# Sums in pieces, a longer warm-up, one more split pair in layer 2, and two pairs of layer 1 in exchanged places

## What was changed

The ninth pair of layer 2 (index 8) goes from U to V. In layer 1 the second and the third pair change kinds (V, P becomes P, V). Both sums are made in two pieces: the first tiles of a block (three for layers 0 and 1, two for layer 2) are summed into a seventeenth column, and the remaining tiles together with that column give the sum; all pieces are made just before layer 2 of some tile: the first pieces at the third and fourth tile of a block, the last pieces at the first tile of the next block or after the last tile. The warm-up in front of the first tile has 34 matmuls and not 24, and 10 more of the same kind stand behind the first layer 0. ScalarE writes the direct output of layer 0 one head earlier.

```diff
...
-KINDS = {1: "UVPPUPVPVP", 0: "UUUU", 2: "UUVUPUVPUP"}
+KINDS = {1: "UPVPUPVPVP", 0: "UUUU", 2: "UUVUPUVPVP"}
 ORDER = (1, 0, 2)
...
 SPLIT_SLOTS = 4
 GATHERS_AFTER = {1: (0, 1, 0, 0, 8), 2: (2, 2, 2)}
+GATHERS_EARLY = (20, 10, 9)
 GATHERS_OF_TILE = (10, 10, 11, 8)
-GATHERS_EARLY = (20, 10, 9)
 D2_AFTER = 6
...
 X1_AFTER = 2
 TRANSPOSES_AFTER = 1
-ADD_01_AFTER = 7
+TILES_IN_PART_01 = 3
+TILES_IN_PART_2 = 2
 DEFER = 2
...
 CPL = CHUNKS // LOADS
 TWICE = 2
-TOGETHER = TPB
-D0_AFTER = 5
+D0_AFTER = 4
 AHEAD = 2
-WARM_UP = 24
+WARM_UP = 34
+FILL_UP = 10
 GATHER_GROUPS = (12, 12, 8, 7)
...
         w0a, w0b = (whole[:, slot].rearrange("p a n -> p (a n)")[:, 0:CHUNKS0 * UNITS]
                     .rearrange("p (c s) -> p c s", s=UNITS) for slot in range(2))
-        direct01 = sb("direct01", [P, P, DIM])
-        direct2 = sb("direct2", [P, P, DIM])
+        direct01 = sb("direct01", [P, P, DIM + 1])
+        direct2 = sb("direct2", [P, P, DIM + 1])
...
             def out_layer2(t):
                 act.wait_ge(s_used, before(t, 2, PAIRS))
-                if t.first % TOGETHER == 0:
-                    wait(act, s_sum2, t.visits(TOGETHER))
+                if t.first % TPB == 0:
+                    wait(act, s_part2, t.blocks())
+                elif t.first % TPB == TILES_IN_PART_2:
+                    wait(act, s_sum2, t.blocks())
                 relu_by_sample(direct2, t, z_of(t, 2)[:], bias[:, 2:3]).then_inc(s_d2, 1)
...
                                x0_bank[nxt.first % 2][0:FIELDS, :]).then_inc(s_xt, 1)
+            def wait_direct01(t):
+                if t.first % TPB == 0:
+                    wait(act, s_part01, t.blocks())
+                elif t.first % TPB == TILES_IN_PART_01:
+                    wait(act, s_sum01, t.blocks())
             def out_layer1(t):
...
                 relu(x2_bank[0:HALF, :], zz[0:HALF, :], bias[0:HALF, 1:2]).then_inc(s_x2, 1)
                 relu(x2_bank[HALF:P, :], zz[0:HALF, :], bias[0:HALF, 1:2]).then_inc(s_x2, 1)
-                if t.first % TOGETHER == 0:
-                    wait(act, s_sum01, t.visits(TOGETHER))
+                wait_direct01(t)
                 relu_by_sample(direct01[HALF:P], t, zz[HALF:P, :], bias[HALF:P, 1:2]).then_inc(s_d01, 1)
...
             def next_direct(t):
                 nxt = t.plus(1)
-                if nxt.first % TOGETHER == 0:
-                    wait(act, s_sum01, nxt.visits(TOGETHER))
+                wait_direct01(nxt)
                 relu_by_sample(direct01[0:HALF], nxt, z_of(t, 0)[HALF:P, :], bias[HALF:P, 0:1]).then_inc(s_d01, 1)
...
                                         ALU.subtract).then_inc(s_rest_v, 1)
-            def layer12(t, layer, xk, between):
+            def layer12(t, layer, xk):
...
                     if KINDS[layer][j] == "V":
                         later.append(j)
-                    if j in between:
-                        between[j]()
                     while later and (later[0] <= j - DEFER or j == PAIRS - 1 or
...
                         rest_of((t, layer, later.pop(0)))
-            def add_dims(out, direct, t, done):
+            def add_tiles(direct, tiles, done):
+                nc.vector.tensor_reduce(direct[:, :, DIM], direct[:, :, 0:tiles * DPT], AX_X, ALU.add).then_inc(done, 1)
+            def add_rest(out, direct, tiles, t, part, done):
                 b = t.blocks()
                 cols = out[:, b * P:(b + 1) * P] if t.turn is None else out[:, bass.ds(b * P, P)]
-                nc.vector.tensor_reduce(cols, direct[:], AX_X, ALU.add).then_inc(done, 1)
-            def add_layer2(t):
+                dve.wait_ge(part, t.blocks(1, 1))
+                nc.vector.tensor_reduce(cols, direct[:, :, tiles * DPT:], AX_X, ALU.add).then_inc(done, 1)
+            def add_rest_of_block(t):
+                dve.wait_ge(s_d01, t.count(2, 2))
+                add_rest(sum01, direct01, TILES_IN_PART_01, t, s_part01, s_sum01)
                 dve.wait_ge(s_d2, t.count(1, 1))
-                add_dims(sum2, direct2, t, s_sum2)
-            def add_layers01(t):
-                dve.wait_ge(s_d01, t.count(2, 2))
-                add_dims(sum01, direct01, t, s_sum01)
+                add_rest(sum2, direct2, TILES_IN_PART_2, t, s_part2, s_sum2)
+            def add_in_gap(t):
+                last = t.plus(-1)
+                if t.first % TPB == 0 and (t.turn is not None or t.first > 0):
+                    add_rest_of_block(last)
+                if t.first % TPB == TILES_IN_PART_2:
+                    dve.wait_ge(s_d2, last.count(1, 1))
+                    add_tiles(direct2, TILES_IN_PART_2, s_part2)
+                if t.first % TPB == TILES_IN_PART_01:
+                    dve.wait_ge(s_d01, last.count(2, 2))
+                    add_tiles(direct01, TILES_IN_PART_01, s_part01)
...
                 if has_layers12(t):
                     dve.wait_ge(s_x1, t.count(2, 2))
-                    layer12(t, 1, x1_bank, {})
+                    layer12(t, 1, x1_bank)
                 if has_layer0(t):
...
                                     first_shift[j][0:ROWS0, 0:c.stop - c.start, :], ROWS0)
                 if has_layers12(t):
-                    if t.first % TOGETHER == 0 and (t.turn is not None or t.first > 0):
-                        add_layer2(t.plus(-1))
+                    add_in_gap(t)
                     dve.wait_ge(s_x2, t.count(2, 2))
-                    ends = t.first % TOGETHER == TOGETHER - 1
-                    layer12(t, 2, x2_bank, {ADD_01_AFTER: lambda: add_layers01(t)} if ends else {})
+                    layer12(t, 2, x2_bank)
             steps(dve, body)
-            add_layer2(Tile(TILES - 1))
+            add_rest_of_block(Tile(TILES - 1))
...
             pe.wait_ge(s_split_h, 1)
             wait_gathers(pe, Tile(0), range(3))
-            for n in range(WARM_UP):
-                nc.tensor.matmul(z[1][:], w_head[:, n % (N // UNITS), :],
-                                 w_head[:, 0:N // UNITS, :].rearrange("p c s -> p (c s)"), start=True, stop=True)
+            def keep_busy(count):
+                for n in range(count):
+                    nc.tensor.matmul(z[1][:], w_head[:, n % (N // UNITS), :],
+                                     w_head[:, 0:N // UNITS, :].rearrange("p c s -> p (c s)"), start=True, stop=True)
+            keep_busy(WARM_UP)
             pe.wait_ge(s_split, 1)
...
                         if not has_layers12(t) and j + 2 < PAIRS0:
                             select(j + 2)
+                    if not has_layers12(t):
+                        keep_busy(FILL_UP)
                 if has_layers12(t):
...
```

More of the change, by code:

```diff
@@ L230, in build_kernel @@
         s_d2 = sem("direct2_ready")
+        s_part01 = sem("three_tiles_of_01_added")
+        s_part2 = sem("two_tiles_of_2_added")
         s_sum01 = sem("sum01_ready")
@@ L856, in mlp_job @@
                     if m == 0:
-                        pe.wait_ge(s_sum01, TILES // TOGETHER * (half + 1) // (B // N))
-                        pe.wait_ge(s_sum2, TILES // TOGETHER * (half + 1) // (B // N))
+                        pe.wait_ge(s_sum01, TILES // TPB * (half + 1) // (B // N))
+                        pe.wait_ge(s_sum2, TILES // TPB * (half + 1) // (B // N))
                 elif layer == 2:
```

## What the kernel has to compute

```python
x0 = xk = e                       # (B, 39, 16), then xk has 64 rows
for idx, (W, b) in enumerate(params):        # three layers of 128 units
    z = relu(einsum('bhd,bkd,hks->bsd', x0, xk, W) + b[None, :, None])
    if idx != 2:
        xk = z[:, :64, :]
        direct.append(z[:, 64:, :])
    else:
        direct.append(z)
z = sum(concatenate(direct, axis=1), axis=-1)          # over the 16 dimensions
h = concatenate([z, dense_ctx], axis=1)
h = maximum(h @ W_top1 + b_top1, 0)
h = maximum(h @ W_top2 + b_top2, 0)
y = h @ W_top3
```

## The kernel as it stood

| | before |
|---|---|
| median of 3 runs | 1295.45 us (1294.12 to 1296.54) |
| the profiled execution: its own time, its span | 1292.88 us, 1290.7 us |
| TensorE matmuls busy | 1230.8 us (95%) |
| VectorE busy | 1090.5 us (84%); in the stretch 502 to 653 us 138.76 of 151 us |
| ScalarE, GpSimd busy | 664.3 us (51%), 909.0 us (70%) |
| one rest on VectorE, on GpSimd | 1.216 us, 2.395 us |
| the sum over dimensions of one block on VectorE | 2.27 us |
| granted TensorE clock, mean; from 60 to 72 us | 0.991; 0.50 |

### Profiler output for the unedited kernel

The page is one execution under the profiler, slowest core; times in us unless marked ns, Lnnn a source line. Parts: engine busy times, 40 slices in busy tenths (PEclk is TensorE's granted clock), DMA queues, the critical chain, the costliest instruction groups (busy, mean ns, idle before and its releaser), DMA issues.

```text
span 1290.7 us, 15168 instructions
## 1 busy us (share of the span) xinstructions
PE 1230.8 (95%) x4038; PEld 761.3 (59%) x4038; DVE 1090.5 (84%) x967; ACT 664.3 (51%) x708; POOL 909.0 (70%) x581
## 2 busy tenths in 40 slices
PE   0489999999999999999999999999999999999998
PEld 0336566666656666666656666666666666666652
DVE  1258988988999988988999888989999988989850
ACT  1135654556555555556555555556655555555532
POOL 6678778787878787787878787787878755555520
PEclk9879999999999999999999999999999999999999
DMA  7199888888998888888987888888988877888500
GB/s 191 31 221 211 193 189 197 193 201 199 216 199 181 189 188 193 199 200 199 220 191 181 189 191 195 191 201 205 220 185 180 189 196 186 194 200 203 132 1 0
DMA packets 134531, 233.55 MB, mean 181 GB/s; under 512 B 16434, under 2 KB 23715, under 8 KB 134401
## 3 DMA queue, kind: packets, MB, share of 16 engines
q1 hardware_dynamic: 83053, 151.03, 50.7%
q10 hardware_dynamic: 41474, 79.71, 24.2%
q0 software_dynamic: 9984, 2.58, 2.3%
HBM read 229.39 MB, written 6.23 MB: 183 GB/s over the span
## 4 chain that ended last, share of the span: by engine, by line
PE 82%; DVE 6%; issue 5%; POOL 4%; DMA 2%; ACT 1%; DVEq 0%; ACTq 0%; POOLq 0%
PE z_odd L844 36%; PE z_even L844 29%; PE z_even L877 8%; PE z_odd L877 4%; DVE whole L734 3%; POOL gathered L484 3%; PE whole_psum L871 1%; DVE whole_psum L734 1%; DVE rest L741 1%; DMA x_rep<-x_rows 1%; PE x_odd L871 1%; PE x_even L897 1%; PE x_even L871 1%; PE x_odd L897 1%; POOL rest L497 1%
## 5 line engine op out<-in xcount | busy, mean ns | idle before, releaser
L497 POOL TENSOR_TENSOR rest<-whole,head 128x1024 fp32r<-128x1024 f32 x256 | 610.2, 2395 | 250.6 <-ACT head L608 247.7
L734 DVE TENSOR_TENSOR whole<-x_banks,x_rep 128x1024 f32<-128x1024 f32 x480 | 567.0, 1212 | 70.9 <-ACT x_banks L566 69.3
L608 ACT CAST head<-whole 128x1024 fp32r<-128x1024 f32 x256 | 268.7, 1050 | 189.8 <-DVE whole L734 134.4
L484 POOL DMA_INDIRECT gathered<-in_tbl,idx x312 | 296.8, 951 | 84.5 <-issue 76.9
L608 ACT CAST head<-whole_psum 128x1024 fp32r<-128x1024 f32 x160 | 162.2, 1014 | 121.8 <-DVE whole_psum L734 116.0
L844 PE MATMUL z_odd<-whole,w_whole 128*128 128x512 f32 x468 | 218.5, 595 | 2.8 <-DVE whole L734 2.8
L734 DVE TENSOR_TENSOR whole_psum<-x_banks,x_rep 128x1024 f32<-128x1024 f32 x160 | 196.1, 1225 | 13.5 <-DMA x_rep<-x_rows 12.0
L741 DVE TENSOR_TENSOR rest<-whole_psum,head 128x1024 fp32r<-128x1024 f32 x160 | 194.6, 1216 | 9.1 <-ACT head L608 8.9
L844 PE MATMUL z_even<-whole,w_whole 128*128 128x512 f32 x428 | 198.5, 592 | 0.0
L844 PE MATMUL z_odd<-head,w_rest 128*128 128x512 f32 x393 | 188.4, 480 | 1.1 <-POOL rest L497 0.6
L844 PE MATMUL z_even<-head,w_rest 128*128 128x512 f32 x375 | 175.2, 467 | 4.4 <-DVE rest L741 4.2
(11 more groups left out here) (90 smaller groups left out, 930.4 us busy)
## 6 DMA issues: line engine op xcount, KB each, us to landing
x_rep<-x_rows SPq DMA_DIRECT2D x128, 512.0 KB, 10.8
x_rep<-x_rows ACTq DMA_DIRECT2D x128, 512.0 KB, 11.8
x_shift<-x_rows SPq DMA_DIRECT2D x93, 546.0 KB
x_rep<-x_rows SPq DMA_DIRECT2D x32, 384.0 KB
x_rep<-x_rows ACTq DMA_DIRECT2D x32, 384.0 KB
x_rep<-x_rows SPq DMA_DIRECT2D x32, 256.0 KB
gathered<-in_tbl,idx POOLq DMA_INDIRECT x312, 7.5
x_rows<-xt_and_ctx SPq DMA_DIRECT2D x32, 78.0 KB
```

Source lines behind the costliest of these rows:

```text
L484: nc.gpsimd.indirect_dma_start(gathered[:, f, :], None, tables[f], bass.IndirectOffsetOnAxis(ap=idx[:, f:f + 1], axis=0)).then_inc(s_gathe ...
L497: nc.gpsimd.tensor_tensor(rest[:, split_slot(product)], whole_slot(product), head[:, split_slot(product)].bitcast(F32), ALU.subtract).then ...
L608: nc.scalar.copy(head[:, split_slot(product)], src).then_inc(s_head, 1)
L734: nc.vector.tensor_tensor(out[0:rows, 0:width, :], xk[0:rows, :].unsqueeze(1).to_broadcast([rows, width, N]), x0, ALU.mult).then_inc(s_pro ...
```

## A guess before measuring

TensorE was taken to set the pace in the steady part, its terms counting 32 times. Savings of 12 + 4 + 1 + 2 less 3 us of stalls made 16 us, giving 1280 us, range 1270 to 1290.

## On the chip

The kernel needs nearly the same time, 0.49% less.

The changed kernel took 1289.42 us (median of 5 runs, 1286.52 to 1289.76) against 1295.05 us before: a ratio of 0.9951, with a 95% interval of 0.9937 to 0.9966. It is faster, by 5.6 us, and not by the 15 us that were forecast; 1289.42 lies inside the stated range of 1270 to 1290 us by a hair, but the gain is about a third of the one predicted.

The account below looks back on a forecast made before the run.

Parts of the forecast that it names:

- The split pair saves 0.37 us a tile, 12 us in all: Ninth pair of layer 2: six split matmuls (1.36 us) replace four fp32 passes (1.72 to 1.76 us), saving 12 us.
- Most of 4.2 us of waits for a rest goes with the sum: Moving the sum of layers 0 and 1 from mid-layer 2 removes most of TensorE's 4.2 us wait; booked 4 us.
- The last sum is 1 us shorter: At the last sum, only 9 of 16 columns are covered, which was booked as 1 us saved.
- VectorE's new rest fits into its waiting time on the mean, and new stalls cost 3 us: VectorE's extra 1.22 us rest per tile fits its 2.2 us wait for layer outputs; 3 us charged for new stalls.
- charged GpSimd: GpSimd's rest for layer 1's second pair, now due earlier behind gathers, was charged 3 us of new stalls.
- The head gives 2 us: At the program's start, a longer warm-up probably keeps TensorE's clock up; only 2 us gain was counted.
- 9 us had been expected: At the head, the longer warm-up was to end layer 0 some 9 us sooner.
- I had named the reason, the load of x_shift: In the first full tile, TensorE waits for x_shift, landed at 98 us behind other loads; so only 2 us counted.

## Afterwards

### Why the gain was a third of the forecast

The main cause: the extra rest on VectorE (1.22 us a tile) pushed ScalarE's copy of the gathered embeddings, which stands behind the third head of layer 1, past the moment when TensorE wants to transpose it. TensorE waited 1.34 us there in each of seven blocks (1.26 in the first), and each wait made its tile 1.7 us longer (37.48 against 35.78 us): 12 us lost. With that one copy moved ahead of the first head, and nothing else touched, the kernel took 1275.5 us, 13.9 us less than the changed kernel and 19.7 us less than the kernel before. That 1289.4 us still lies inside the stated range of 1270 to 1290 us is luck: the forecast had no term for this loss, and only its margin held it.

Point by point:

- *The split pair saves 0.37 us a tile, 12 us in all.* Right. Normal tiles went from 36.15 to 35.78 us.
- *Most of 4.2 us of waits for a rest goes with the sum.* Right in kind, too small in size: a recorded wait of 0.60 us cost its tile 1.09 us (37.24 against 36.15), so the seven were worth 7.6 us. With only sums, exchange and warm-up changed, and the ninth pair in fp32, no steady tile was longer than 36.17 us and the kernel took 1286.3 us. With the exchange taken back instead, these seven waits did not come back either, so the exchange did not cure them. That the sums did rests on the trace of before, in which the late rest, at 662.76 us, stands behind the sum that begins at 659.44 us.
- *The last sum is 1 us shorter.* The instruction is, the kernel is not. The sum took 1.35 us and not 2.29, but TensorE has other matmuls in between and takes the sum up 7.9 us after its end (1263.78 against 1255.86 us; before, 7.0 us after). From the end of the last layer 2 to the end of the span both kernels take 34.5 us. The term was worth nothing; the 0.6 us by which the stretch from the last layer 0 to the end became shorter (96.5 against 97.1 us) lie ahead of the sum.
- *VectorE's new rest fits into its waiting time on the mean, and new stalls cost 3 us.* This is the step that failed. The mean was right: VectorE was busy 146.3 of 151 us (from 502 to 653 us), and in no steady tile did TensorE wait for it. But its waiting time lies ahead of layer 2, and the extra rest lies behind it, at the end of layer 2; nothing absorbs it before layer 1 of the next tile. Everything that hangs on VectorE's products there, ScalarE's heads and the copy behind them, is 1.22 us later, and TensorE comes 0.38 us earlier. That makes 1.60 us; against TensorE's first pair the copy started 1.73 us later, so 0.13 us have no name here. The copy had 0.36 us between its end and the transposes, of which 0.13 us always pass, so 0.23 us were free: 1.73 - 0.23 = 1.50 us, and the transposes did start 1.51 us later behind that pair than before (3.22 against 1.71 us). I had charged GpSimd, and not looked at ScalarE's order of work at all. What was charged to GpSimd, a rest behind gathers, came once in the trace, as a wait of 3.8 us in the first full tile, and no loss of its own can be seen there, since a wait for a load followed it. In the steady tiles GpSimd was close, too: with the exchange of the two pairs taken back, two GpSimd rests stood in a row, three tiles of four took 36.25 us and the kernel 1297.4 us, 2 us more than before the change.
- *The head gives 2 us.* It took some. The first layer 0 was out of the way 4.8 us sooner (layer 1 began at 78.50 us, before at 83.27), where 9 us had been expected, and what followed gave it all back. In the traces the steady tiles begin 3.9 us later than before (142.05 against 138.19 us), because TensorE waited 3.73 us for the load of x_shift and then ran the next layer 0 at 1.2 GHz at first, in 9.38 us and not 6.17; up to 2.2 us of the 3.9 is that the execution traced before was faster than its median. The longer warm-up is not the reason: with the old one the kernel took 1288.5 us, 0.9 us less, within the uncertainty, and its steady tiles began at 142.38 us. I had named the reason, the load of x_shift, and still booked a gain.

Over the 29 tiles from the third layer 0 start to the last, the traces give the sum: 29 x 0.38 = 11.0 us and 7 x 1.09 = 7.6 us gained, 7 x 1.70 = 11.9 us lost, 6.7 us net; the starts themselves are 6.4 us closer. With 0.6 us at the tail and the 3.9 us lost at the head this is the 3.1 us between the two spans; the medians lie 5.6 us apart. Without the 12 us the forecast of 1280 us would have been 3 to 4 us too high, and that nearness would have been luck in part: the waits for a rest were worth 3.6 us more than booked, the last sum and the head together at least 3 us less.

The transposes start at 600.59 us where the copy ends at 600.46, and 0.12 to 0.13 us stand between the two in each of the seven blocks. The Trainium skill (Perfetto Trace Analysis, "Tensor Engine Instruction (MATMUL, LD_WEIGHTS)") says that the start which the profile gives for an instruction of TensorE is the moment at which it begins to read its operands, after all its semaphores are satisfied. The traces agree: no transposes of these blocks start before the copy has ended. That the copy is the true releaser is shown by the run that moved it, in which the seven waits are gone.

### What to carry to other kernels

Slack of an engine has a place. Before work is added to one, find the wait that holds its slack and ask what is released between the new work and that wait, on every engine down the line, once-per-block instructions included; the mean busy share does not show it. An instruction that runs once in four tiles and sits behind others in its engine's order belongs where that engine idles, not where its input happened to be asked for. And a change of several parts can hide a cure of one line: here the line was worth more than twice what the whole change gave.

### What the runs showed of the hardware

A wait of TensorE cost more than its recorded idle time: 0.60 us recorded made a tile 1.09 us longer, 1.34 us recorded made it 1.70 us longer. The 1.70 us can be found in the starts: the transposes came 1.51 us later behind the pair ahead of them, and the matmul behind the transposes 0.19 us later behind these (0.81 against 0.62 us).

The clock at the head did not follow the length of the warm-up. The stretch from 104 to 108 us, with its granted clock in the third column from the end, reads in the changed kernel

```profile
104.00:108.00 4.00, 4.00 (x6) 1.69 (x5) 4.00 (x5) 0.00 (x0) 2.83 (x3) 0.50 0.34 64
```

and in the kernel with the ninth pair in fp32, which has the same warm-up

```profile
104.00:108.00 4.00, 4.00 (x11) 1.72 (x10) 4.00 (x6) 0.51 (x1) 2.92 (x4) 1.00 0.30 55
```

The first had just waited 3.73 us and ran at 0.50, which is 1.2 GHz; the second had not waited and ran at 1.00, which is 2.4 GHz. Between 60 and 80 us the latter ran at 0.50 throughout in spite of 34 warm-up matmuls, and with TensorE busy all the time. The changed kernel, with the same 34, was granted 0.95 from 68 to 72 us and 1.00 from 72 to 80 us, and the kernel with 24 of them was granted 1.00 from 72 to 80 us as well. The Trainium skill (TensorE: Matmul & The Clock Gate, "What's actually happening") says that the number of slow matmuls at a start differs from run to run of the same kernel; the two traces with 34 warm-up matmuls, of kernels that do the same work in that stretch, agree.

The load of x_shift did not follow the work that it waits for. In the changed kernel the x_rows store ahead of it was issued at 73.79 us, in the kernel before at 78.56; x_shift was issued 9.6 and 3.0 us later, at 83.42 and 81.54. In the changed kernel this is when the last x_rep load issued ahead of the store had landed, 18.4 us after its issue at 65.01 us; that the store stood behind these loads is inferred from the times, and no run here separates it. The store that came 4.8 us sooner brought x_shift no sooner.
